# Attention scores of a fused transformer layer as seven block products per pair of token rows and column part

**Trace summary.** How to read it: one execution, slowest core, us unless ns; L and a number is a source line. 1 busy time by engine, 2 the same in 40 slices (tenths; PEclk the granted TensorE clock), 3 DMA queues, 4 the chain that set the end, 5 groups by cost and what they waited for, 6 DMA issues and landing times.

```text
span 1470.2 us, 20579 instructions; the slowest of 8 cores (1465.8 to 1470.2 us)
## 1 busy us (share of the span) xinstructions
PE 1445.8 (98%) x6836; PEld 646.9 (44%) x6836; DVE 979.0 (67%) x1170; ACT 338.1 (23%) x537; POOL 134.4 (9%) x185
## 2 busy tenths in 40 slices
PE   6999999999999999999999999999999999999997
PEld 2444444444444444444444444444444444444443
DVE  1688653444453338799988788488696588783857
ACT  4101211122212202123321123321233211333112
POOL 1100000000000000000003210022200033000210
PEclk9999999999999999999999999999999999999999
DMA  9995548623449537542247961059921379413497
GB/s 177 171 156 86 89 90 138 114 33 76 93 87 163 96 116 242 154 137 80 72 96 114 155 122 57 19 95 189 137 72 37 72 121 181 84 54 87 65 209 299
DMA packets 92085, 170.37 MB, mean 116 GB/s; under 512 B 40659, under 2 KB 49363, under 8 KB 83792
## 3 DMA queue, kind: packets, MB, share of 16 engines
q0 software_dynamic: 25472, 80.88, 35.9%
q1 hardware_dynamic: 65936, 87.13, 20.6%
q10 hardware_dynamic: 576, 1.05, 0.3%
HBM read 165.99 MB, written 46.15 MB: 144 GB/s over the span
## 4 chain that ended last, share of the span: by engine, by line
PE 96%; DMA 2%; DVE 0%; issue 0%; ACT 0%; DVEq 0%; ACTq 0%; POOL 0%; POOLq 0%
PE pb L640 46%; PE pb L819 21%; PE pb L702 8%; PE pb L719 8%; PE pb L502 7%; PE pb L854 4%; DMA zd<-s_cp 1%; PE pb L657 1%; PE pb L485 1%; DMA s_wf<-wq 1%; PE pb L771 1%; PE pb L669 0%; PE pb L856 0%; PE pb L838 0%; PE pb L747 0%
## 5 line engine op out<-in xcount | busy, mean ns | idle before, releaser
L819 PE MATMUL pb<-s_po,s_x 128*128 128x512 bf16 x864 | 192.6, 379 | 0.1
L640 PE MATMUL pb<-s_x1t,s_wu 128*128 128x512 f16 x768 | 177.5, 379 | 0.0
L819 PE MATMUL pb<-s_po,s_x2s 128*128 128x512 bf16 x672 | 148.0, 379 | 1.9 <-DVE s_cp L1344 1.6
L340 POOL DMA_DIRECT2D zd<-s_cp x112 | 97.0, 1054 | 546.3 <-DVE s_cp L1344 529.9
L1277 DVE SCALAR_TENSOR_TENSOR s_wu<-s_q8u,s_su 128x2048 bf16<-128x2048 int8 x64 | 143.6, 2283 | 0.0
L819 PEld LDWEIGHTS pb<-s_po,s_x 128*128 128x128 bf16 x864 | 83.5, 98 | 103.0 <-issue 4.4
L1035 ACT ACTIVATE s_cp<-pb 128x512 f32<-128x512 f32 x112 | 65.6, 598 | 259.8 <-PE pb L819 151.8
L640 PE MATMUL pb<-s_tf,s_su 128*128 128x512 f16 x512 | 120.0, 379 | 0.0
L640 PEld LDWEIGHTS pb<-s_x1t,s_wu 128*128 128x128 bf16 x768 | 72.8, 98 | 90.7 <-issue 6.9
L1297 DVE SCALAR_TENSOR_TENSOR s_po<-s_q8w,s_sdl 128x4096 bf16<-128x4096 int8 x24 | 106.0, 4418 | 8.6 <-DMA s_q8w<-dnq 8.5
L719 PE MATMUL pb<-s_wo,s_ct 128*128 128x512 bf16 x512 | 111.2, 379 | 0.0
(11 more groups left out here) (182 smaller groups left out, 1739.1 us busy)
## 6 DMA issues: line engine op xcount, KB each, us to landing
zd<-s_cp POOLq DMA_DIRECT2D x112, 256.0 KB, 10.4
s_q8u<-upq SPq DMA_DIRECT2D x64, 256.0 KB, 2.7
s_q8w<-dnq SPq DMA_DIRECT2D x28, 512.0 KB, 6.0
s_w<-wk POOLq DMA_DIRECT2D x8, 1024.0 KB, 17.3
s_w<-xk POOLq DMA_DIRECT2D x8, 1024.0 KB, 19.9
s_w<-wv POOLq DMA_DIRECT2D x8, 1024.0 KB, 9.0
s_z<-xr SPq DMA_DIRECT2D x8, 1024.0 KB, 16.2
s_wo<-wo POOLq DMA_DIRECT2D x8, 1024.0 KB, 17.4
```

The source lines that it names most:

```text
L340: e.dma_start(zd[i, :, q:q + 512], s_cp[k][:, :], accum_op=ALU.add).then_inc(d_ba[k], 16)
L640: mm = e.matmul(out, lhs(N, s, c), rhs(N, s, c), start=(c == 0 and s in (1, 5, 2)), stop=(c == 7), skip_group_check=(s not in (1, 5, 2)))
L819: mm = e.matmul(pb[bank][:, :], down_lhs(F, s, c, r), po_slot(F, kind)[:, c, :], start=(c == 0 and s in (1, 2, 5)), stop=(c == 7), skip_gr ...
```

**Starting point.**

| | us |
|---|---|
| median of 3 runs | 1476.57 |
| lowest and highest | 1474.42, 1540.1 |
| the profiled execution | 1471.73 |
| its span, slowest of 8 cores | 1470.2 |
| PE busy in the span | 1445.8 (98%) |
| DVE busy | 979.0 (67%) |
| ACT busy | 338.1 (23%) |

**Task.**

```python
def attn(x, w_qkv, b_qkv, w_out, b_out):               # x: 4 x 2048 x 2048, one head
    q, k, v = split(einsum('bsh,oh->bso', x, w_qkv) + b_qkv, 3)
    scores = einsum('bqh,bkh->bqk', q, k) / sqrt(2048)
    context = einsum('bqk,bkh->bqh', softmax(scores), v)
    return einsum('bsh,oh->bso', context, w_out) + b_out

x = layernorm(x + attn(x, ...))
x = layernorm(x + ffn(x, ...))        # 2048 -> 8192 -> 2048, 4-bit weights and low-rank parts
```

**Modification.** The scores are computed as eight sub-problems of 256 rows by 1024 keys (`SUB`: a pair of row blocks and a column part, whose keys are 512 own tokens and 512 of the other half). Each takes seven products of 8 matmuls, 448 matmuls in place of 512. DVE makes the block sums of x (`xt_sum`, 16 instructions of 128x2048) and of G (`gs_a`, `gs_b`, 16 instructions of 128x1024), ACT copies three partial results of each sub-problem out of the bank, and DVE adds three and takes four maxima. Each column part has a maximum of its own for the exponentials; `s_ww` rescales the parts to the common maximum when `s_finish` normalises. The buffers of the sums lie where the panels of x for P x were loaded, so that these loads are issued later, during the last two sub-problems. The order of `pt_sums`, `sums_a` and of the tail of the G stage changes with it.

```diff
@@ -64,8 +64,12 @@
-    XKP = [A0 + 57344, B0, B0 + 8192, B0 + 16384, B0 + 24576, B0 + 40960, B0 + 49152, B0 + 57344]
-    WVP = [B0 + 32768] + XKP[1:]
+    XKP = [B0 + 40960, B0 + 49152, B0 + 16384, B0, B0 + 8192, B0 + 24576, B0 + 57344, B0 + 32768]
+    WVP = XKP
+    s_xt1 = [at(f"s_xt1{f}", [128, 8, 512], BF16, off) for f, off in enumerate((B0 + 40960, B0))]
+    s_xt2 = [at(f"s_xt2{f}", [128, 8, 512], BF16, off) for f, off in enumerate((B0 + 49152, B0 + 8192))]
+    s_xt4 = [at(f"s_xt4{f}", [128, 8, 512], BF16, off) for f, off in enumerate((B0 + 16384, B0 + 24576))]
+    s_p = [at(f"s_p{k}", [128, 2, 4, 512], BF16, off) for k, off in enumerate((A0 + 57344, B0 + 57344))]
...
@@ -275,15 +290,51 @@
-        def scores_tile(k):
-            if k < 8:
-                return [(0, 0), (0, 1), (1, 0), (1, 1), (0, 2), (0, 3), (1, 2), (1, 3)][k]
-            return k // 4, k % 4
-
-        SCORE_K = {scores_tile(k): k for k in range(32)}
-
-        def score_bank(n, kb):
-            return OB[SCORE_K[n, kb] % 8]
+        SUB = [(0, 0), (1, 0), (0, 1), (1, 1), (2, 0), (2, 1), (3, 0), (3, 1)]
+        LAST_SUB = [2, 3, 5, 7]
+        HEAD_S = [(0, 1), (1, 1), (0, 2), (1, 2), (0, 5), (1, 5), (0, 6), (1, 6), (0, 7), (1, 7), (0, 4), (0, 3), (1, 4),
+                  (2, 1), (1, 3), (3, 1), (2, 5), (2, 6), (2, 2), (2, 7), (3, 5), (2, 4), (3, 6), (2, 3), (3, 2), (3, 7)]
+        ORD_S = HEAD_S + [k for k in sorted(((m, s) for m in range(8) for s in STEPS),
+                                            key=lambda k: 7 * k[0] + 2 * STEPS.index(k[1])) if k not in HEAD_S]
+        PS = {k: i + 1 for i, k in enumerate(ORD_S)}
+
+        def exps_ahead(m, s):
+            return [m - 2] if s == 1 and m >= 2 else []
+
...
@@ -308,18 +359,21 @@
-            for n, j in ((5, 5), (6, 6), (7, 0), (7, 1), (7, 2), (7, 3), (7, 4), (7, 7)):
-                e.wait_ge(pc_12, n + 1)
-                if j == 7:
-                    e.wait_ge(p_c, 1)
+            for j, last in enumerate(((6, 5), (6, 6), (6, 4), (7, 5), (7, 6), (7, 4))):
+                e.wait_ge(p_s, PS[last])
                 e.dma_start(s_pan[1][j][:, :, :], xk[j, :, :, :]).then_inc(d_pan[j], 16)
-            e.wait_ge(p_s, 32)
+            e.wait_ge(p_s, 56)
+            e.dma_start(s_pan[1][7][:, :, :], xk[7, :, :, :]).then_inc(d_pan[7], 16)
+            e.wait_ge(d_tr[2], 16)
...
@@ -681,27 +740,72 @@
...
+            def s_product(m, s):
+                n, F = SUB[m]
+                bank = {1: BETA, 6: BETA, 7: BETA, 4: BETA, 5: GAMMA, 3: GAMMA, 2: ALPHA}[s][m]
+                if s == 1:
+                    if m == 0:
+                        rows_of(0, 4)
+                    if m < 4:
+                        e.wait_ge(vc_11, 5 + m)
                     else:
-                        n0, kb0 = scores_tile(k - 8)
-                        e.wait_ge(a_exp, 4 * n0 + kb0 + 1)
-                for c in range(c0, c1):
-                    if k == 0 and c in (0, 8, 14):
-                        rows_of(0, {0: 4, 8: 7, 14: 8}[c])
-                    if k == 4 and c % 4 == 0:
-                        e.wait_ge(d_xo[c // 4], 16)
-                    r = s_xq[:, c, kb * 512:kb * 512 + 512] if kb < 2 else \
-                        s_xos[c // 4][:, c % 4, (kb - 2) * 512:(kb - 2) * 512 + 512]
-                    mm = e.matmul(pb[bank][:, :], s_g[:, n, c, :], r, start=(c == 0), stop=(c == DC - 1))
-                if c1 == DC:
-                    mm.then_inc(p_s, 1)
+                        e.wait_ge(v_mx, VS[m - 4, "a11"])
+                elif s == 2:
+                    if m == 0:
+                        rows_of(0, 8)
+                    if m < 2:
+                        e.wait_ge(vc_12, 7 + m)
+                    else:
+                        e.wait_ge(v_mx, VS[m - 2, "a12"])
+                elif s == 5:
+                    if m < 2:
+                        e.wait_ge(ac_21, 7 + m)
+                        e.wait_ge(v_c, 1)
+                    else:
+                        e.wait_ge(a_exp, AS[m - 2, "21"])
+                    e.wait_ge(v_gs, GS["a", n] - 2)
+                    e.wait_ge(v_xt, XT[1, F])
+                elif s == 6:
+                    e.wait_ge(a_exp, AS[m, 1])
+                    e.wait_ge(v_gs, GS["a", n])
+                    e.wait_ge(v_xt, XT[2, F])
+                elif s == 7:
+                    e.wait_ge(a_exp, AS[m, 6])
+                    e.wait_ge(v_gs, GS["a", n] - 1)
+                    e.wait_ge(v_xt, XT[3, F])
+                elif s == 4:
+                    e.wait_ge(a_exp, AS[m, 7])
+                    e.wait_ge(v_xt, XT[4, F])
+                else:
+                    e.wait_ge(v_mx, VS[m, "a22"])
+                    e.wait_ge(v_gs, GS["b", n])
+                    if m == 0:
+                        e.wait_ge(d_xo[2], 16)
+                        e.wait_ge(d_xo[3], 16)
+                for c in range(8):
+                    mm = e.matmul(pb[bank][:, :], s_lhs(n, s, c), s_rhs(F, s, c),
+                                  start=(c == 0 and s in (1, 5, 2)), stop=(c == 7),
+                                  skip_group_check=(s not in (1, 5, 2)))
+                mm.then_inc(p_s, 1)

             def out_part(t, c0, c1):
                 i, j = t // 4, t % 4
...
-                    e.wait_ge(v_const, 2)
-                    e.wait_ge(vc_12, 8)
-                    for i in range(NT):
-                        mm = e.matmul(pb[7][:, i:i + 1], s_cacc[:, i * 128:i * 128 + 128], s_one[:, 0:1],
-                                      start=True, stop=True)
-                    mm.then_inc(p_c, 1)
-                scores_part(k, 0, DC)
+                if (N, s) == (7, 7):
+                    s_product(*ORD_S[0])
+            s_product(*ORD_S[1])
+            e.wait_ge(v_cacc, DC)
+            e.wait_ge(v_const, 2)
+            e.wait_ge(ac_21, 7)
+            for i in range(NT):
+                mm = e.matmul(pb[2][:, i:i + 1], s_cacc[:, i * 128:i * 128 + 128], s_one[:, 0:1],
+                              start=True, stop=True)
+            mm.then_inc(p_c, 1)
+            for m, s in ORD_S[2:]:
+                s_product(m, s)
             for N, s in ORD_PC:
                 product(N, s)
...
+            def exps(m):
+                n, F = SUB[m]
+                h = n % 2
+                e.wait_ge(v_mx, VS[m, "x12"])
+                e.wait_ge(v_sm, SM[m])
+                if F == 0 and n == 1:
+                    e.wait_ge(p_c, 1)
+                elif F == 0 and n >= 2:
+                    e.wait_ge(d_tr[2 * n - 4], 16)
+                    e.wait_ge(d_tr[2 * n - 3], 16)
+                src = {"11": s_t[:, m % 2, :], "21": pb[BETA[m]][:, :], "22": s_u3s[:, m % 2, :], "12": s_u2[:, m % 2, :]}
+                for k in EXP:
+                    row, half = int(k[0]) - 1, int(k[1]) - 1
+                    e.activation(s_p[h][:, row, F + 2 * half, :], src[k], AF.Exp, bias=s_be[:, h, row, F:F + 1], scale=RSQH,
+                                 accum_out=s_sm[:, h, row, F, half:half + 1]).then_inc(a_exp, 1)
+                if m in LAST_SUB:
+                    e.wait_ge(v_sm, SM["w", n])
+                    e.activation(s_ww[:, h, :, :], s_dd[:, h, :, :], AF.Exp).then_inc(a_exp, 1)
+
+            for m, s in ORD_S:
+                for x in exps_ahead(m, s):
+                    exps(x)
+                if s == 1:
+                    e.wait_ge(p_s, PS[m, 1])
+                    if m < 2:
+                        e.wait_ge(vc_11, 7 + m)
+                    else:
+                        e.wait_ge(a_exp, AS[m - 2, "11"])
+                    e.activation(s_t[:, m % 2, :], pb[BETA[m]][:, :], AF.Copy).then_inc(a_exp, 1)
+                elif s == 6:
+                    e.wait_ge(p_s, PS[m, 6])
+                    if m < 2:
+                        e.wait_ge(vc_12, 7 + m)
+                    else:
+                        e.wait_ge(a_exp, AS[m - 2, "12"])
+                    e.activation(s_u2[:, m % 2, :], pb[BETA[m]][:, :], AF.Copy).then_inc(a_exp, 1)
+                elif s == 7:
+                    e.wait_ge(p_s, PS[m, 7])
+                    if m == 0:
...
@@ -1156,6 +1304,36 @@
+            def xt_sum(kind, F):
+                q = slice(512 * F, 512 * F + 512)
...
+                for j in range(2):
+                    c, c2 = slice(4 * j, 4 * j + 4), slice(8 + 4 * j, 12 + 4 * j)
+                    if kind == 1:
+                        e.wait_ge(d_xo[j], 16)
+                        e.tensor_sub(s_xt1[F][:, c, :], s_xos[j][:, :, q], s_xq[:, c, q]).then_inc(v_xt, 1)
+                    elif kind == 2:
+                        e.wait_ge(d_xo[2 + j], 16)
+                        e.tensor_sub(s_xt2[F][:, c, :], s_xos[2 + j][:, :, q], s_xt1[F][:, c, :]).then_inc(v_xt, 1)
+                    elif kind == 3:
+                        e.wait_ge(d_xo[2 + j], 16)
+                        e.tensor_sub(s_xos[j][:, :, q], s_xos[2 + j][:, :, q], s_xos[j][:, :, q]).then_inc(v_xt, 1)
+                    else:
```

(208 more changed lines are left out.)

89 lines of the change are left out of this document (65 added, 24 removed).

**Predicted.** PE was taken to bound the kernel where the change acts, its scores matmuls following without a gap. Removed matmuls -13.8 us, start +4 and end +7 gave about -3 us: 1473 us, range 1463 to 1483.

**Effect.** The edit cost 4.6% of the run time.

The changed kernel takes 1544.17 us (median of 4 runs, 1543.36 to 1548.02) where the kernel before takes 1476.62 us; the ratio is 1.0456 with a 95% interval of 1.044 to 1.0472. It is 68 us slower, and it was forecast to be 3 us faster. Medians are over all executions of a kernel, ratios leave out those in which one die ran at a lower clock than the other (the one of 1540.1 us of the kernel before is of them), and a time told without a median is that of one execution without this. The profiled execution took 1543.95 us, and the spans of its cores fall into two sorts: 1536.8 to 1542.6 us on cores 0, 2, 4 and 7, 1494.0 to 1500.5 us on cores 1, 3, 5 and 6.

A forecast was written before the change was run, and what follows sets the result against it.

The forecast's parts named there:

- The later panel loads should land in time.: Panel loads of x, issued later than before: claimed to land in time, with no term in the sum.
- The gain: Scores matmuls on PE: 64 of 512 removed, 13.8 us all on the path, the ceiling of what is won.
- The start of the stage: Scores start: PE waits behind G sums, sums of x and first exponentials; 3 to 5 us of gaps, 4 in the sum.
- The end of the stage: Scores end into P x: sums ready 19 to 23 us after the last scores matmul, 5 to 9 us of stall.
- The rival in the prediction, stalls in every sub-problem: Scores: each sub-problem waits for earlier exponentials behind DVE's queue, 1.5 us each; with both ends about 1483 us; no separate chance.
- VectorE's order: Scores end: DVE reaches the last add 3 to 4 us late, behind two rounds of transposed sums at 2.8 us each.

**Why the prediction was wrong.**

The prediction took the kernel to save 13.8 us of matmuls, to lose about 4 us at the start of the scores stage and about 7 us at its end, and to come out at 1473 us, with 1483 us as the upper bound. It took 1544.17 us.

**The main cause.** The block sums of x occupy the buffers into which the panels of x for the next stage used to be loaded, so the change issues these loads during the last two sub-problems instead of at the start of the stage. There the third of them is issued half a microsecond behind the transpose of a finished row block of P, and four more follow within 11 us. On four of the eight cores, which set the time, the slowest transpose then lands after 80 to 83 us instead of 5 to 7, and the third panel after 58 to 61 us, where a load alone takes 8 to 11. On the slowest core PE waited 47.4 us for the third panel and some 30 us more for sums and adds on VectorE that waited for the transposes. Holding the loads back until the transposes had landed, with everything else of the change in place, brought the kernel to 0.9998 of the time before (0.9983 to 1.0013), with no transpose over 7.1 us. Loading the panels this late in the kernel before, with its plain scores, brought that from 1474.34 to 1539.7 us. Why the two kinds of transfer slow each other down so much was not found out.

**The step that failed: "The later panel loads should land in time."** The prediction gave no reason for this sentence and put the loads at nothing in its sum; they cost 47.4 us of waiting for one panel, and the transposes that they slowed down some 30 us more. The trace of the kernel before did hold a warning: its transpose issued at 251.9 us, during the burst of panel loads, landed after 21.6 us beside a median of 4.8. The prediction used the median. Nothing waited for the slow one then, and the change made something wait. Even so that warning would have given some 14 us of loss, not 68: there the loads were queued ahead of the transpose, and with five panel loads queued ahead of the last two transposes the changed kernel took 1490.65 us beside 1477.07 for the kernel before. That the other order is so much worse could not be seen in the kernel before.

The Trainium skill, page "Advanced Engine Details and Errata", section "X-Bar Transpose (TRN2)", says that transpose DMAs are as fast as regular ones on this chip. The traces do not agree, and the measurement decides. With nothing else in flight a block of 128x2048 bf16 (half a megabyte) mostly landed in 4.2 to 4.9 us, and a plain load of twice the size on the same queue in 4.9 us (core 4 of the kernel before). With loads issued just behind it the slowest transpose of the changed kernel took 80 to 83 us on four cores and 32 to 40 on the others.

**The gain: right in size.** 64 matmuls fewer at 0.215 us are 13.8 us. In the changed kernel the scores end at 326.0 us instead of 335.1 on core 4, 9.1 us earlier; over the eight cores it is 9.1 to 11.8 us, 10 on average.

**The start of the stage: right in size, 4 us forecast.** 13.8 less the 9.1 of core 4 leaves 4.7 us, less the average of 10 it leaves 3.8. On core 4 the trace names 2.3 us of waits, 1.9 for the first exponentials and 0.4 for the last add of G; what the rest is stays open.

**The end of the stage: right in size with the loads held back, though PE waits for something else.** I forecast that the sums of the last transposed rows would be ready 19 to 23 us after the last scores matmul, and 5 to 9 us of stall for them. In the run with the loads held back they were ready after 23 us, but PE had been held up elsewhere by then: it waits 7.0 us in all, 5.5 of them for the third panel on core 4 (5.7 on the slowest core) and 0.4 to 0.6 for the sums. The wait for the panel is the price of holding the load back: it was issued at 322.0 us on core 4, when the transposes had landed, and at 313.8 where only this load was left as early as its buffer allows. Next to it stands a cost that I had not counted. A timeline of PE on core 4 with the loads held back:

```profile
323.48 3.62 PE L702 MATMUL pb<-s_pt,s_w 128*128 128x512 bf16 x16
332.57 4.00 PE L702 MATMUL pb<-s_pt,s_w 128*128 128x512 bf16 x9 [5.48 <-DMA s_w<-xk]
...
346.82 1.89 PE L702 MATMUL pb<-s_tp,s_su 128*128 128x512 bf16 x8 [0.41 <-DVE s_tp L1379]
```

L702 is a product of P x. Nine matmuls in 4.00 us are 0.44 us each, twice the steady 0.215: after the idle time the clock was at its lower level, 1.2 GHz, with a granted clock of 0.50 from 334 to 338 us and 0.87 over 326 to 352 us. The Trainium skill, page "TensorE: Matmul & The Clock Gate", section "Part 1: The HAM clock gate (the "warmup" mystery)", describes this gate, which halves the rate after PE has been idle; the trace agrees. At 0.22 us more each, these 9 and the 6 behind them cost about 3 us. So of some 10 us of gain, waits of 7.0 us in place of 0.8 and about 3 us at the lower clock take 9, and the kernel with the loads held back ends where the kernel before did. The seven products gain nothing that can be measured here even when the transfers are kept apart.

**The rival in the prediction, stalls in every sub-problem, did not happen.** From the first product of the scores to the last PE waited 1.9 us for the exponentials in all.

**VectorE's order.** I had seen that two rounds of transposed sums stand ahead of the last add, and priced that at 3 to 4 us. It multiplied the slow transposes: the last add waited for them, 18.9 us of PE's time. With the sums moved behind the last normalisation and nothing else changed the kernel took 1534.67 us in one run, about 9 us less. With the loads held back as well it took 0.9999 of the time before (0.9986 to 1.0012), where holding the loads back alone gave 0.9998, so with quick transposes the order is worth nothing that can be measured.

**What to carry to other kernels.**

When a change takes a buffer into which a later stage is prefetched, the price is in the new time of the load, not in its bytes: list what else is in flight at that time, and look in the old trace for the slowest landing of each kind, also where nothing waited for it. Keep loads from being issued behind a running transpose; a wait on the transpose's semaphore ahead of the load won 70 us here, at the price of a wait of 5.7 us for the load that it held back. And an engine with a fixed order should not wait for a transpose ahead of work that the next transpose depends on.

**What the runs showed of the hardware.**

- A DMA transpose from SBUF to SBUF and converting loads from HBM (fp32 to bf16) issued from 0.5 us behind it on slow each other down on some cores: on core 4 a packet of the transposing queue took 0.32 us instead of 0.027, and the core moved 76 GB/s on average from 312 to 384 us, where the kernel before moved 155 from 232 to 280. Five loads issued 11 to 14 us ahead of a transpose kept their pace, and the transpose landed 21 to 24 us after its issue.
- In the profile of the changed kernel one core of each two neighbours (0 and 1, 2 and 3, 4 and 5, 6 and 7) was hit far harder: the transposes of cores 0, 2, 4 and 7 took up to 79.5 to 82.8 us, those of cores 1, 3, 5 and 6 up to 32.2 to 39.8. By the spans of its other three runs the cores that are hit change from run to run, and in one of them two pairs had no core over 1508 us. In each of the twelve pairs of three profiles (the changed kernel, the one with the sums moved, the one with a single load behind the transpose) the core that fared worse had issued its transpose later by its own clock, by 0.5 to 2.9 us. In the fourth profile with loads behind a transpose, the kernel before with late loads, this held in two pairs of four: core 4 issued 0.9 us before core 5 and took 70.8 us where core 5 took 28.6. So the order of issue in a pair does not decide it by itself. Whether the two cores share something that the first to come holds was not tried, nor whether a load without conversion does the same.
